# Attention steps of 128 and 256 keys: the next input is normalised and turned at the head of the step, and query transposes begin in the other PSUM bank

### What does this kernel compute?

```python
xn = layernorm(x) * g_in
q = xn @ Wq                      # 16 heads x 64
k, v = split(xn @ Wkv)           # one head, shared
# layers 2 and 3: q, k = l2norm(q), l2norm(k), times learned scales
logits = q @ k.T + bias          # causal, plus one null key
out = softmax(logits) @ v
x = x + layernorm(out @ Wo) * g_out
```

### What does the change do?

In narrow steps the statistics of `after` move from behind head 13 to behind head 1, and its normalisation from behind head 14 to behind head 4; GpSimd computes its reciprocal deviation at the head of its own step program. In steps 1, 2 and 3 of each layer TensorE turns the input before the first scores, and ScalarE copies it before the first exponentials. In all steps the turned input goes to `misc[1]`, and query groups 0 and 2 go to `misc[1]`, 1 and 3 to `misc[0]`; the waits follow the banks: the turn waits for the copy of query group 2 (`m.count(GROUPS, -1)`), the first query projection for that of group 3, query group 0 for the keys and group 1 for the copy of the output.

```diff
--- before.py
+++ after.py
@@ -84,7 +84,8 @@
 VECTOR_AT_WIDE = dict(keys_values=2, normalize=(6, 8), query_squares=(4, 6), split_keys=10, null_weights_t=9, keys_t=10,
                       output_stats=11, input_stats=12, null_scores=14, add_output=15, input_norm=13)
 VECTOR_AT_NARROW = dict(keys_values=3, normalize=(7, 8), query_squares=(4, 6), split_keys=5, null_weights_t=8, keys_t=10,
-                        output_stats=12, input_stats=13, null_scores=14, add_output=15, input_norm=14)
+                        output_stats=12, input_stats=1, null_scores=14, add_output=15, input_norm=4)
+INPUT_FIRST = (1, 2, 3)
 
 
 def at(h, where):
@@ -543,6 +544,9 @@
 
             def step(layer, s):
                 m, after = Step(layer, s + 1), Step(layer, s + 2)
+                pairs = lot(lots_of(s)[0])[1] == 2
+                if after.exists() and pairs:
+                    input_rstd(after)
                 if s >= 1:
                     spread_reciprocals(Step(layer, s - 1), 1)
                 if m.exists():
@@ -558,9 +562,8 @@
                     null_products(s // 2 - 1)
                 if s >= 1:
                     output_rstd(Step(layer, s - 1))
-                if after.exists():
+                if after.exists() and not pairs:
                     input_rstd(after)
-                pairs = lot(lots_of(s)[0])[1] == 2
                 if not pairs:
                     spread_reciprocals(Step(layer, s), 0)
                 if m.exists():
@@ -651,7 +654,7 @@
                 act.wait_ge(xn_t_ps, m.count(1, 1))
                 if m.layer is not None:
                     act.wait_ge(q_ps, m.count(2, 0))
-                act.activation(xn_t[:], misc[0][:, 0:P], ACT.Copy, scale=pick(g_in, m.of_layer())
+                act.activation(xn_t[:], misc[1][:, 0:P], ACT.Copy, scale=pick(g_in, m.of_layer())
                                ).then_inc(xn_t_sb, 1)
 
             def raw_queries(m, half):
@@ -672,7 +675,7 @@
 
                     act.wait_ge(scores_ready, m.count(HEADS, -HEADS))
                 b, hs = m.c % BATCH, slice(GROUP * g, GROUP * (g + 1))
-                act.copy(q_stack[:, b, hs, :].rearrange("p h c -> p (h c)"), misc[g % 2][:]
+                act.copy(q_stack[:, b, hs, :].rearrange("p h c -> p (h c)"), misc[1 - g % 2][:]
                          ).then_inc(q_ready, 1)
 
             def reciprocals_wide(n, half):
@@ -726,6 +729,8 @@
                         for j in due(i, T_LAG):
                             if not on_vector(j):
                                 copy_probs(layer, j)
+                        if h == 0 and s % STEPS in INPUT_FIRST:
+                            input_t(m)
                         exponentials(layer, i)
                     if h % HALF == 0 and layer * UNITS + k >= HALF:
                         null_exponentials(Step(layer, (k - 1) // HEADS), (k - 1) % HEADS // HALF)
@@ -739,7 +744,7 @@
                             position_silu(1, l)
                     if not m.exists():
                         continue
-                    if h == places["input_t"]:
+                    if h == places["input_t"] and s % STEPS not in INPUT_FIRST:
                         input_t(m)
                     for half in at(h, places["raw_queries"]):
                         raw_queries(m, half)
@@ -1329,8 +1334,8 @@
             def input_t(m):
                 pe.wait_ge(xn_ready, m.count(1, 1))
                 if m.layer is not None:
-                    pe.wait_ge(q_ready, m.count(GROUPS, 0))
-                pe.transpose(misc[0][:, 0:P], xn[:], ident[:]).then_inc(xn_t_ps, 1)
+                    pe.wait_ge(q_ready, m.count(GROUPS, -1))
+                pe.transpose(misc[1][:, 0:P], xn[:], ident[:]).then_inc(xn_t_ps, 1)
 
             def project_kvn(m):
                 pe.wait_ge(xn_t_sb, m.count(1, 1))
@@ -1341,6 +1346,8 @@
             def project_q(m, half):
                 if half == 0:
                     pe.wait_ge(xn_t_sb, m.count(1, 1))
+                    if m.layer is not None:
+                        pe.wait_ge(q_ready, m.count(GROUPS, 0))
                 else:
                     pe.wait_ge(kvn_sb, m.count(1, 1))
                 mm(misc[half][:], xn_t[:], pick(w_q, m.of_layer())[:, 512 * half:512 * (half + 1)]
@@ -1361,7 +1368,7 @@
                 pe.wait_ge(q_low, m.count(2, g // 2 + 1))
                 if g >= 2:
                     pe.wait_ge(q_ready, m.count(GROUPS, g - 1))
-                elif g == 1:
+                elif g == 0:
                     pe.wait_ge(keys_ready, m.count(1, 1))
                 elif before is None:
                     pe.wait_ge(q_raw_sb, m.count(2, 1))
@@ -1370,7 +1377,7 @@
                 else:
                     pe.wait_ge(y_sb_ready, before.count(1, 1))
                 for i in range(GROUP):
-                    ins = mm(misc[g % 2][:, P * i:P * (i + 1)],
+                    ins = mm(misc[1 - g % 2][:, P * i:P * (i + 1)],
                              q_split[:, GROUP * g + i].rearrange("p i d -> p (i d)"), ident_r[:])
                 ins.then_inc(q_t_ps, 1)
 
@@ -1498,6 +1505,9 @@
                 places = TENSOR_AT_WIDE if lot(lots_of(s)[0])[1] == 1 else TENSOR_AT_NARROW
                 m = Step(layer, s + 1)
                 before = Step(layer, s - 1) if s >= 1 else None
+                head = s % STEPS in INPUT_FIRST
+                if head:
+                    input_t(m)
                 for i, k, h in heads_of(s):
                     if k == lot(i)[0]:
                         scores(layer, i)
@@ -1523,7 +1533,7 @@
                             project_output(before)
                     if not m.exists():
                         continue
-                    if h == places["input_t"]:
+                    if h == places["input_t"] and not head:
                         input_t(m)
                     if h == places["project_kvn"]:
                         project_kvn(m)
```

### What does the profiler show before the change?

The page is one execution under the profiler, slowest core; times in us unless marked ns, Lnnn a source line. Parts: engine busy times, 40 slices in busy tenths (PEclk is TensorE's granted clock), DMA queues, the critical chain, the costliest instruction groups (busy, mean ns, idle before and its releaser), DMA issues.

```text
span 654.7 us, 13854 instructions
## 1 busy us (share of the span) xinstructions
PE 609.8 (93%) x4190; PEld 457.8 (70%) x4190; DVE 492.4 (75%) x1759; ACT 473.4 (72%) x1345; POOL 321.6 (49%) x388
## 2 busy tenths in 40 slices
PE   6988888999999999898999999999898999999995
PEld 3556666777776777666777777777666777777774
DVE  3665478787786877888888788777898788787673
ACT  1634688777777787778876878778778886877872
POOL 3332255354344262777656556263786756636200
PEclk7998999999999999999999999999999999999999
DMA  6910407999977002400000000000000000000000
GB/s 137 252 52 2 128 3 174 174 99 232 198 92 257 2 2 93 166 2 1 1 1 2 1 2 2 2 1 2 1 6 1 6 6 2 6 6 1 6 1 8
DMA packets 26919, 34.81 MB, mean 53 GB/s; under 512 B 4816, under 2 KB 15440, under 8 KB 26848
## 3 DMA queue, kind: packets, MB, share of 16 engines
q1 hardware_dynamic: 21424, 25.01, 11.9%
q10 hardware_dynamic: 5424, 8.93, 10.6%
HBM read 25.03 MB, written 8.91 MB: 52 GB/s over the span
## 4 chain that ended last, share of the span: by engine, by line
PE 69%; ACT 12%; issue 9%; DVE 8%; SPq 1%; DMA 1%; POOL 0%; POOLq 0%; DVEq 0%; ACTq 0%
PE bank L1213 55%; PE bank L1399 11%; ACT probs L692 4%; DVE probs L1027 2%; ACT probs_t L706 2%; ACT q_stack L675 2%; PE bank L1441 1%; ACT o_t L683 1%; DVE o_t L1064 1%; ACT q_raw L666 1%; DMA bias<-in_sw_up 1%; PE bank L1447 1%; ACT xn_t L654 0%; ACT bias L617 0%; DVE neg_max L1027 0%
## 5 line engine op out<-in xcount | busy, mean ns | idle before, releaser
L1027 DVE CUSTOM_DVE_ANT_0 probs<-bank,bias,neg_null 128x128 f32<-128x128 f32 (+3 forms) x384 | 202.8, 547 | 87.9 <-PE bank L1213 82.4
L692 ACT ACTIVATE probs<-probs,neg_max 128x128 f32<-128x128 f32 (+3 forms) x384 | 215.7, 565 | 51.7 <-DVE neg_max L1027 49.9
L706 ACT COPY probs_t<-bank 128x512 f32<-128x512 f32 (+2 forms) x240 | 122.5, 512 | 73.4 <-PE bank L1399 72.2
L1213 PE MATMUL bank<-keys,q_stack 128*128 128x128 f32 (+3 forms) x384 | 153.8, 412 | 1.7 <-issue 1.3
L1399 PE MATMUL bank<-ident,probs 128*128 128x128 f32 x960 | 152.4, 273 | 1.1 <-ACT probs_t L706 0.6
L1213 PE MATMUL bank<-probs_t,values 128*64 128x256 f32 x960 | 124.6, 389 | 11.9 <-DVE o_t L1064 6.9
L1399 PEld LDWEIGHTS bank<-ident,probs 128*128 128x128 f32 x960 | 116.2, 140 | 18.9 <-issue 1.8
L1213 PE MATMUL bank<-keys,q_ones 128*128 128x128 f32 (+3 forms) x384 | 119.2, 323 | 0.0
L1213 PEld LDWEIGHTS bank<-probs_t,values 128*64 128x64 f32 x960 | 61.2, 136 | 48.8 <-issue 19.7
L1213 PEld LDWEIGHTS bank<-keys,q_stack 128*128 128x128 f32 x384 | 73.5, 191 | 29.6 <-issue 25.5
L1213 PEld LDWEIGHTS bank<-keys,q_ones 128*128 128x128 f32 x384 | 73.3, 191 | 10.8 <-issue 10.8
(11 more groups left out here) (154 smaller groups left out, 882.1 us busy)
## 6 DMA issues: line engine op xcount, KB each, us to landing
rel_bias<-m_bias ACTq DMA_DIRECT2D x2, 4096.0 KB, 47.8
bias<-rel_bias SPq DMA_DIRECT2D x2, 4096.0 KB, 14.1
bias<-in_attn_bias SPq DMA_DIRECT2D x1, 4096.0 KB, 40.3
bias<-in_attn_bias SPq DMA_DIRECT2D x1, 3072.0 KB, 29.8
bias<-in_attn_bias SPq DMA_DIRECT2D x1, 2048.0 KB, 9.7
bias<-in_attn_bias SPq DMA_DIRECT2D x1, 1024.0 KB, 10.9
w_q<-in_w_q SPq DMA_DIRECT2D x1, 1024.0 KB, 5.2
x_res<-in_x SPq DMA_DIRECT2D x2, 256.0 KB, 6.7
```

Source lines behind the costliest of these rows:

```text
L692: act.activation(probs[:, i % RING, cols], probs[:, i % RING, cols], ACT.Exp, bias=neg_max[:, s % BATCH, h:h + 1], scale=-1.0, accum_out=s ...
L706: act.copy(probs_t[:, i % T_RING, 0:n * w], probs_t_bank[i % 2][:, 0:n * w]).then_inc(copied_scalar, 1)
L1027: dve.tensor_tensor_reduce(probs[:, i % RING, cols], scores_ps[i % 2][:, cols], part[:, h, :], -1.0, neg_null[:, s % BATCH, h:h + 1], ALU. ...
L1213: return pe.matmul(to, stationary, moving, start=start, stop=stop, skip_group_check=True)
```

### What were the times without the change?

| | |
|---|---|
| measured, 3 runs | 660.0, 659.48, 657.34 us; median 659.48 |
| profiled execution | 656.5 us, span 654.7 us |
| granted TensorE clock, mean | 0.992 |
| TensorE (PE) busy | 609.8 us, 93% |
| VectorE (DVE) busy | 492.4 us, 75% |
| ScalarE (ACT) busy | 473.4 us, 72% |
| GpSimd (POOL) busy | 321.6 us, 49% |
| chain that ended last | PE 69%, ACT 12%, issue 9%, DVE 8% |

### What happened to the run time?

Change in run time: +1.4%.

| | before | after |
|---|---|---|
| median, 6 runs each on the same chips | 659.74 us (656.79 to 661.22) | 668.53 us (664.38 to 671.91) |
| ratio, 95% interval | | 1.0144 (1.0114 to 1.0175) |
| profiled execution | 656.5 us, span 654.7 us | 670.03 us, span 668.2 us |
| granted TensorE clock, profiled | 0.992 | 0.976 |

The change made the kernel 1.4% slower. The profiled execution after is one of the slower of its six, so its 13.5 us over the profile before are more than the 8.8 us between the medians. The six runs after had granted clocks of 0.974 to 0.986, and the lower clocks go with the longer times: 664.38 us at 0.986, 671.91 us at 0.974.

What follows compares the result with a forecast made beforehand. Bound: TensorE's idle time in narrow steps, nine times 1.82, 16 us. Up to 0.97 us per boundary, against a hold of about 0.5 us, nets about 0.45 us; over nine boundaries about 4 us, so 655.5 us (650 to 661).

Steps and rivals of the forecast that it cites:

- the gain could only be TensorE's idle time in narrow steps: Narrow steps: no engine saturated, TensorE's order fixed, so only its idle time, 1.82 us in the stretch read, can be gained.
- the key projection's wait for the turned input would go: Step boundary: TensorE's 0.51 us wait for ScalarE's copy goes, as the input is normalised earlier and turned before the scores.
- the boundary that the forecast read: Step 1 to step 2 of layer 2, taken for nine such boundaries, three a layer.
- up to 0.97 us: Claimed most gain per narrow-step boundary, before the new wait is set against it.
- the first and the third: Waits before the query transposes (0.20 us) and the key projection (0.51 us), both claimed to be removed.
- The wait for the copied output ahead of the query transposes: Boundary: TensorE idles 0.20 us until VectorE has copied the output; claimed removed by using the keys' bank.
- the size of the new wait: Ahead of the scores: the turn waits for query group 2's copy, holding TensorE about 0.5 us, less ScalarE's gain.
- a gain of ScalarE: Boundary: a lighter VectorE end of step helps ScalarE and shortens the hold of about 0.5 us; no separate size.
- The strongest way to the slow side: Hold ahead of the scores paid in full, each boundary loses 0.5 us: 664 us; slower by over 0.5% had chance 0.14.
- the other half of that slow case: Head of step: the two moved VectorE pieces fall among the logits; part of the 0.5 us loss per boundary.

### Why was the prediction wrong?

The forecast was 655.5 us (650 to 661), a gain of 4 us. Measured were 668.53 us, 1.44% (1.14% to 1.75%) slower than the kernel before.

**The main cause.** The turn (the transpose of the next input) was put ahead of the first scores in nine steps, steps 1 to 3 of each layer, into a bank that ScalarE was still copying queries out of. TensorE takes its work in order, so it waits for that copy, and the scores wait with it, though they don't need it: 9.8 us in nine waits, 1.09 us each on average. Taking only that placement back, with every other part of the change kept, gave 657.50 us, 0.9986 of the kernel before. Adding only that wait to the same kernel, with no turn behind it, gave 668.09 us, 1.0134 of the kernel before. Those two runs bracket the loss from both sides. With the turn ahead of the scores in step 1 but in columns that nobody copies from, step 1 took 17.38 us in layers 2 and 3, against 17.78 us with the turn behind and 18.43 us with the wait and a full clock. So in step 1 the place was right and the bank was wrong. That kernel still had the wait in steps 2 and 3 and took 665.66 us; none was run without the wait in all nine.

**What the loss is made of.** In part it is delay at full clock: with the wait, steps 1, 2 and 3 are 0.65, 0.68 and 0.94 us longer than without it in layer 2, and 0.64, 0.70 and 0.90 us in layer 3; with layer 1 (0.55, 0.37 and 0.66 us) that is 6.1 us. The rest is the clock. In step 1 of each layer, in the profiled execution, the granted clock fell from 2.4 to 1.2 GHz just behind the wait, and step 1 took 22.02 and 21.32 us in layers 2 and 3; in a kernel with useless matmuls in the idle time the clock stayed full, and the step took 18.43 and 18.42 us. With layer 1 (21.18 against 19.70) that is 8.0 us in this execution, one of the slower. By the measured times it was less: filling step 1 took the ratio from 1.0144 to 1.0093, 3.4 us. At an equal mean clock of 0.986 one run of the changed kernel took 664.38 us and one with the filling 664.29, three with the turn behind 657.3 to 657.6, about 7 us apart; a mean clock does not say where the clock fell. I read the 11 us between the changed kernel (668.5) and the one with the turn behind (657.5) as 6 to 7 us of delay and about 4 us of clock, an estimate from these figures.

**Point by point.**

- That the gain could only be TensorE's idle time in narrow steps was right. So was that the key projection's wait for the turned input would go: 0.51 us at the boundary that the forecast read, 4.8 us in total before and 1.4 after.
- The forecast's gain of "up to 0.97 us" a boundary adds three waits (0.20, 0.26 and 0.51 us), but it says only of the first and the third, 0.71 us, that the change removes them. The gain was there in part: without the wait for the queries' copy, steps 0 to 4 together were 1.14 us (layer 2) and 1.19 us (layer 3) shorter than before, for three boundaries each, and the turn ahead of the scores without that wait took another 0.40 us off step 1.
- The wait for the copied output ahead of the query transposes (counted as 0.20 us a boundary) was worth little. In part it moved to the second group of transposes, 0.53 us at the same boundary. The new bank order alone measured 1.0004 of the time before, and with it TensorE idled 0.49 us ahead of the scores in place of 0.26.
- The step that failed is the size of the new wait, from the queries' copy to the turn. The forecast saw it, and put "about 0.5 us" on it at each of nine boundaries, less a gain of ScalarE. It measured 1.09 us on average. Two things were missed. First, one boundary stood for all nine: there the scores of the kernel before began 0.01 us after the copy, so the copy seemed the whole hold, but at each layer's third boundary they began 0.70 to 0.81 us ahead of it already, which the trace before shows, and there TensorE waited 1.38 us. Second, the schedule of before was taken as fixed, and the same change lets TensorE arrive earlier: at the boundary that the forecast read, the scores start 0.41 us ahead of the copy without the wait, and with it 0.84 us after, 1.25 us apart. Those are the 0.41 us of its lead, 0.57 us of the first copy, 0.14 us from its end to the turn, and 0.13 us from there to the scores. An engine that is freed earlier waits longer for one that is not.
- That ScalarE would gain from a lighter end of VectorE's step did not shorten the hold: its copy stands behind the exponentials of the last pair of heads, in order, and began when those were done (302.30 us at that boundary).
- The strongest way to the slow side was named rightly in kind (the hold paid in full, 664 us) and given too little weight (0.14 for slower by over 0.5%). At full clock it was about right in size too: with the wait and the idle time of step 1 filled, steps 0 to 4 together were 1.09 us (layer 2) and 1.07 us (layer 3) longer than before, 0.36 us a boundary against its 0.5. It stopped short of the measured time by 4.5 us because the clock was not in the forecast. The profile before, with 1.00 in all attention steps, did not show that idle time at the end of step 0 and the head of step 1 could cost TensorE its clock.
- The moved statistics and normalisation, the other half of that slow case, cost nothing: with them and the turn behind, the kernel measured 0.9986 (0.9969 to 1.0004) of before.

**What stays open.** Why the clock falls in step 1 in some executions and not in others. It fell behind the wait in all three layers of one execution, and in one layer of another (the kernel with the wait alone). It also fell twice without it: in an execution with the banks alone changed, where TensorE idled 0.70 us ahead of the first scores, and in the one with the turn in columns that nobody copies from, in the middle of step 1. How often each kernel meets it would take many traces. Over all runs the mean clocks were 0.974 to 0.986 for the changed kernel and 0.978 to 0.990 with the turn behind.

### What carries over to other kernels?

Before work is put ahead of the critical instructions of an in-order engine, read what that work waits for, not only what it costs: here 0.3 us of turning brought 1.09 us of waiting, because its bank was still being read. Read it at every boundary that the change touches, not at one, and size such a wait from where the engine will arrive after the change, not from where it stood before. And when a stage has small gaps on TensorE already, check the granted clock stage by stage: here a step with an idle gap of 0.96 us took up to 3.6 us longer by the clock alone, in one execution.

### What did the runs show of the hardware that was not expected?

TensorE's clock fell to half in a stretch in which it was mostly busy. In the kernel after the change it was busy 8.91 of the 10 us before, then idle for 0.96 us:

```profile
280.99 0.30 PE L1338 MATMUL bank<-ident,xn 128*128 128x128 f32 x1 [0.96 <-ACT q_stack L678]
```

The clock was 0.88 in the window from 280 and 0.50 in the one from 282; it was back at full behind 290. With 1.51 us of useless matmuls in the gap the clock stayed at 1.00 in that step of all three layers, in the one trace taken. That the matmuls are what kept it is not shown: with the wait alone and no such matmuls it stayed at 1.00 behind 0.86 us of idle time too, in two layers of three. The Trainium skill ("TensorE: Matmul & The Clock Gate", Part 1: The HAM clock gate) says that the hardware watches activity in a window that is free-running and does not start with the kernel. By that rule the same kernel can meet the fall or not; the runs agree (granted clocks of 0.974 to 0.986 for six runs of one kernel, 664.38 to 671.91 us). The same part tells of a kernel whose TensorE idles only briefly between groups of matmuls and whose clock goes down and up again. The trace here agrees: the idle stretch ahead of the fall was 0.96 us.

In the tail such a fall also found other work: the last output projection, 16 matmuls, took 3.41 us in the profiled run after the change and 2.02 us in that before, behind the same wait of 1.32 us in both. The clock after the change was 0.60 in the window from 660 to 662 and 0.54 in the next. That is 1.4 us of the difference of those two executions which the change did not make directly.
